# A graph layer on one core: first round, hole, first and last block rebuilt, and four rows that follow one another on each partition of an early base unit

## The chip, the cores and the metric

One core of one Trainium2 chip. The metric is the device time of one execution in microseconds; the time before is the median of three runs.

## The reference

A layer over a graph of N = 10000 nodes with H = 512 features and E = 5000 edges, each with 128 attributes. dst is sorted, src isn't.

```python
row, col = (edge_index[0], edge_index[1])                 # src, dst
edge_feature = silu(edge_rbf @ We1 + be1) @ We2 + be2
msg = edge_feature * x[col]
agg = segment_sum(msg, row, num_segments=N_NODES)
h = x + (silu(agg @ Wn1 + bn1) @ Wn2 + bn2)
out = layernorm(x + h)                                     # over the 512 features
```

All in float32. A node without an outgoing edge has agg = 0, so its row is layernorm(2x + r) with one row r that all such nodes share. At most 5000 nodes have edges.

## The kernel before, in words

Float32 products are made of three matmuls: each operand is split into a high part (rounded) and a low part (the difference), and hi·lo + hi·hi + lo·hi are summed in PSUM.

**First half: 10 rounds of 4 tiles** (m, j), tick 4m + j, of 125 edges each. edge_attr of a round is loaded (`load_attr`, L245), turned by four transposes (`turn_attr`, L687), split into attr_T_hi on ACT (`split_attr`, L501) and attr_T_lo on DVE (`attr_low`, L950). `layer1` (L695) makes four chunks of the hidden layer, `hidden` (L507) applies silu on ACT, twice (the rounded part and the whole), `hidden_low` (L954) the difference on DVE. `layer2` (L710) makes a tile's edge features with 13 matmuls into one of two z_banks, the last of them the bias be2. `message` (L959) on DVE multiplies them with rows of x that POOL gathered (`gather_dst`, L344, four gathers a round, two rounds ahead), and `scatter_msg` (L384) on POOL writes the messages to msg_rows in DRAM, sorted by src. `sent_by` (L220) says how many scatters have gone by a tick: 2·(tick − 5), until it has caught up with tick.

**The sort by src** runs beside it on all engines: one-hot tables of each edge's node (`edge_hots`, L945), counts of all nodes (`all_counts`, L730, 40 matmuls), a running sum up_to over nodes on DVE (L1192), and start_of from it (L1142). Then, in 11 sort slots (`sort_slot`, L223), `places` (L744), `pairs` (L760), `find` (L768) on TensorE find each edge's place: ACT copies pairs out, POOL clears the pairs that aren't earlier (`earlier_only`, L377, an affine_select), and find of slot n is done in slot n + 1. `index_tables` (L1042) turn places into index lists in ticks 22 to 30. `shared_row` (L797) makes r.

**Base units.** The 10000 rows of x are also normalised as 2x + r for all nodes without edges: 20 units u of 512 rows (the last has 272), in a ring of four buffers. LOAD_TICK (L50) gives the tick in which SP loads a unit, and L52 how many ticks later each step comes: sums and two bn_stats on DVE (`base_step`, L1003), squares of two tiles (L543) and the normalising (L563) on ACT, the power −1/2 on POOL (L410), the store. Units below PLAIN, the first eleven, are stored by SP in one plain DMA (L285); the nine behind them by POOL, tile by tile, with indices that leave out the nodes that have edges (L417). A load waits until the store of the unit four before has landed (`wait_base_landed`, L186). In `base_step` of SP (L267):

```python
x[u * M:u * M + full * P, :].rearrange("(k p) h -> p k h", p=P)
```

partition p holds rows p, 128 + p, 256 + p and 384 + p of the unit, 2 KB pieces each.

**The hole and the second half.** When the last scatter has landed, `load_msgs` (L250) loads the first 512 sorted rows in four chunks of columns, `turn_msgs` (L872) transposes them, `scan` (L1208) on DVE adds up equal nodes, `split_agg` (L622) on ACT and `agg_low` (L1220) on DVE split the result. Then 10 blocks of 512 edges: `layer3` (L886) column by column into two y_banks, `update` (L630) silu on ACT, `update_low` (L1226), `layer4` (L901) tile by tile into three banks, `out_sum` (L1238) adds 2x + bn2 on DVE, statistics (two tiles by squares on ACT, `square_out` L649, two by bn_stats), `rstd_out` (L445) on POOL, `shift_out` (L1271), `norm_out` (L642) on ACT, `scatter_out` (L454). The last block takes its tiles in the order 3, 0, 1, 2 and normalises them in three groups (`groups_in_second`, L217).

Each engine runs its instructions in the order of this program; waits are on semaphores. Engine, line and names are those of the listing.

## Time and profile before

| | us |
|---|---|
| median of three runs | 490.21 (488.44 to 491.43) |
| the profiled execution's own time | 485.52 |
| its span (first to last instruction) | 483.8 |
| TensorE busy | 432.9 (89%) |
| VectorE (DVE) busy | 360.4 (75%) |
| ScalarE (ACT) busy | 283.2 (59%) |
| GpSimd (POOL) busy | 279.8 (58%) |
| granted clock of TensorE, mean over the span | 0.966 of full |

The span begins with the first instruction of the profile. Round 2 begins at 62.95, tile (5,1) at 124.06; the last matmul of the first half's tiles ends at 205.34, the first transpose of the second half starts at 216.66, layer 4 of the first block at 234.79. In rows of the trace, a time comes first, then the duration; PE is TensorE, SPq SyncE's own DMA queue; tile names are cut to their first words (be_parts is be2_parts, bn_row is bn2_row, rstd and shift keep theirs). "[2.13 <-DVE start_of L1142]" is idle time before the instruction, and what ended it.

### The profile page before, as it was taken

How to read it: one execution, taken by the hardware profiler on the slowest of the kernel's cores; microseconds unless marked ns; L12 is line 12 of the kernel's file. 1: busy time of each engine (PE TensorE's matmuls, PEld its weight loads, DVE VectorE, ACT ScalarE, POOL GpSimd, SP SyncE). 2: the span in 40 equal slices, each digit the busy share in tenths (PEclk: the TensorE clock that was granted, in tenths of full speed). 3: DMA queues.
4: the chain of work that ended last, by engine and by line, in shares of the span. 5: the costliest groups of instructions: out<-in, count | busy, mean ns of one | idle time of the engine just before them, and what ended most of it. 6: DMA issues, size and time to landing. Idle time of an engine off the chain costs nothing.

```text
span 483.8 us, 6603 instructions
## 1 busy us (share of the span) xinstructions
PE 432.9 (89%) x2155; PEld 347.5 (72%) x2155; DVE 360.4 (75%) x846; ACT 283.2 (59%) x505; POOL 279.8 (58%) x265
## 2 busy tenths in 40 slices
PE   3898999999999988908999899899999998999950
PEld 2586888888887766606888688688888887888830
DVE  2985468788999984326688969797999896978440
ACT  4343536678766765704356575676858677684630
POOL 4834586758865687417224255836677748726361
PEclk9998999999999999967999999999999999999985
DMA  5475578579978899979673334663549443302120
GB/s 178 136 202 155 158 198 251 167 235 306 285 238 301 268 288 358 303 202 374 256 269 112 123 124 165 222 238 108 186 166 327 165 158 123 124 33 101 43 89 22
DMA packets 53594, 93.81 MB, mean 194 GB/s; under 512 B 16184, under 2 KB 18240, under 8 KB 53560
## 3 DMA queue, kind: packets, MB, share of 16 engines
q1 hardware_dynamic: 26116, 48.25, 30.0%
q0 software_dynamic: 27024, 44.60, 29.0%
q10 hardware_dynamic: 420, 0.54, 0.4%
q8 instruction: 17, 0.28, 0.2%
q14 instruction: 17, 0.14, 0.1%
HBM read 57.98 MB, written 40.96 MB: 205 GB/s over the span
## 4 chain that ended last, share of the span: by engine, by line
PE 41%; DVE 5%; ACT 3%; issue 2%; DMA 2%; POOL 1%; POOLq 0%; DVEq 0%; ACTq 0%; SPq 0%
PE y_bank L893 6%; PE y_bank L898 6%; PE y_bank L894 6%; PE z_bank L909 4%; PE z_bank L914 4%; PE z_bank L910 4%; PE s_bank L882 3%; PE s_bank L909 2%; PE s_bank L914 2%; PE s_bank L910 2%; DMA msg_rows<-rows,pos_int 1%; DVE act_lo L939 1%; DVE agg_T L1216 1%; ACT squares L543 1%; ACT base L563 1%
## 5 line engine op out<-in xcount | busy, mean ns | idle before, releaser
L939 DVE TENSOR_TENSOR act_lo<-silu,act_hi 128x500 fp32r<-128x500 f32 (+2 forms) x80 | 52.7, 673 | 36.2 <-ACT silu L639 31.7
L720 PE MATMUL z_bank<-we_lo,act_hi 128*125 128x512 f32 x160 | 66.1, 413 | 3.9 <-DVE rows L965 2.0
L350 POOL DMA_INDIRECT rows<-in_x,dst_int x40 | 54.2, 1355 | 26.2 <-issue 10.7
L893 PE MATMUL y_bank<-act_hi,wn_lo 128*128 128x512 f32 (+1 forms) x160 | 63.0, 394 | 5.6 <-ACT silu L639 4.7
L389 POOL DMA_INDIRECT msg_rows<-rows,pos_int x40 | 53.7, 1344 | 18.5 <-DVE rows L965 8.3
L458 POOL DMA_INDIRECT out_rows<-rows,store_index x40 | 42.9, 1073 | 35.9 <-ACT rows L646 26.7
L721 PE MATMUL z_bank<-we_hi,act_hi 128*125 128x512 f32 x160 | 63.4, 396 | 0.0
L894 PE MATMUL y_bank<-act_hi,wn_hi 128*128 128x512 f32 (+1 forms) x160 | 62.2, 389 | 0.0
L563 ACT ACTIVATE base<-base,base_shift,base_rstd 128x512 f32<-128x512 f32 (+1 forms) x79 | 59.4, 810 | 4.6 <-DVE base_shift L1038 4.6
L627 ACT ACTIVATE act_hi<-agg_T 128x512 fp32r<-128x512 f32 (+1 forms) x40 | 24.9, 622 | 53.2 <-DVE agg_T L1216 53.0
L400 POOL DMA_INDIRECT rows<-in_x,own_index x40 | 41.3, 1032 | 21.6 <-issue 21.3
L514 ACT ACTIVATE act_hi<-y_bank,be_col 128x500 fp32r<-128x500 f32 x40 | 27.2, 679 | 43.0 <-PE y_bank L708 28.6
L1216 DVE TENSOR_TENSOR_SCAN agg_T<-mask,agg_T,s_bank 128x512 f32<-128x512 bf16 (+1 forms) x36 | 44.0, 1242 | 5.1 <-PE s_bank L882 5.0
L725 PE MATMUL z_bank<-we_hi,act_lo 128*125 128x512 f32 x160 | 45.5, 399 | 2.1 <-DVE act_lo L939 1.7
L965 DVE TENSOR_TENSOR rows<-z_bank,rows 125x512 f32<-125x512 f32 x40 | 27.5, 687 | 22.1 <-PE z_bank L728 21.6
L637 ACT ACTIVATE act_hi<-y_bank,bn_col 128x512 fp32r<-128x512 f32 (+1 forms) x40 | 27.0, 674 | 28.3 <-PE y_bank L898 27.6
L909 PE MATMUL z_bank<-wn_lo,act_hi 128*128 128x512 f32 (+1 forms) x108 | 43.4, 402 | 0.0
L417 POOL DMA_INDIRECT out_rows<-base,base_index x35 | 37.5, 1072 | 10.1 <-issue 9.9
L898 PE MATMUL y_bank<-act_lo,wn_hi 128*128 128x512 f32 (+1 forms) x160 | 42.4, 387 | 0.0
L910 PE MATMUL z_bank<-wn_hi,act_hi 128*128 128x512 f32 (+1 forms) x108 | 42.3, 392 | 0.0
L451 POOL TENSOR_TENSOR out_rstd<-out_var,minus_half 128x4 f32<-128x4 f32 (+2 forms) x12 | 13.7, 1143 | 46.9 <-DVE out_var L1268 46.9
L893 PEld LDWEIGHTS y_bank<-act_hi,wn_lo 128*128 128x128 f32 x160 | 30.4, 190 | 13.3 <-ACT silu L639 6.0
(183 smaller groups left out, 1058.6 us busy)
## 6 DMA issues: line engine op xcount, KB each, us to landing
base<-in_x SPq DMA_DIRECT2D x19, 1024.0 KB, 7.7
out_rows<-base SPq DMA_DIRECT2D x11, 1024.0 KB, 11.9
msgs<-msg_rows SPq DMA_DIRECT2D x8, 1024.0 KB, 9.5
attr<-in_edge_attr SPq DMA_DIRECT2D x9, 250.0 KB
base<-in_L_gnn_We SPq DMA_DIRECT2D x4, 256.0 KB, 7.3
base<-in_L_gnn_Wn SPq DMA_DIRECT2D x1, 1024.0 KB, 5.3
msgs<-in_L_gnn_Wn SPq DMA_DIRECT2D x1, 1024.0 KB, 7.9
msgs<-msg_rows SPq DMA_DIRECT2D x4, 256.0 KB, 3.6
```

What stands on the lines that cost most here:

```text
L350: pool.indirect_dma_start(out=rows[0:RP, xd_slot(m), j, :], out_offset=None, in_=x, in_offset=bass.IndirectOffsetOnAxis(ap=dst_int[:, J * ...
L389: pool.indirect_dma_start(out=msg_rows[:, :], in_=rows[0:RP, xd_slot(m), j, :], in_offset=None, out_offset=bass.IndirectOffsetOnAxis(ap=po ...
L563: nc.scalar.activation(t, t, ACT.Identity, bias=base_shift[0:n, u % 2, k:k + 1], scale=base_rstd[0:n, u % 2, k:k + 1]).then_inc(s["base_ro ...
L720: pe.matmul(bank, hi[:, k, :], we2_lo[:, k, :], start=(k == 0), stop=False)
L721: pe.matmul(bank, hi[:, k, :], we2_hi[:, k, :], start=False, stop=False)
L893: pe.matmul(bank, wn1_lo[:, k, w], act_hi[:, 0, k, e], start=(k == 0), stop=False)
L894: pe.matmul(bank, wn1_hi[:, k, w], act_hi[:, 0, k, e], start=False, stop=False)
L898: mm = pe.matmul(bank, wn1_hi[:, k, w], act_lo[:, 0, k, e], start=False, stop=(k == C - 1))
L909: pe.matmul(bank, act_hi[:, 1, k, w], wn2_lo[:, k, :], start=(k == 0), stop=False)
L910: pe.matmul(bank, act_hi[:, 1, k, w], wn2_hi[:, k, :], start=False, stop=False)
L939: nc.vector.tensor_tensor(target, whole, high.bitcast(F32), ALU.subtract).then_inc(s[name], 1)
L1216: nc.vector.tensor_tensor_scan(agg_T[:, n % AGGS, w], mask[:, m % 2, w], s_bank[c % 2][:, w], agg_T[:, (n - C) % AGGS, M - 1:M] if m else ...
```

## The change

- **Attributes and biases.** edge_attr, be1 and bn1 reach the kernel in another memory layout: edge_attr as [128, 5000], be1 and bn1 as columns. `turn_attr` and the transposes of the biases are gone; ACT and DVE split the loaded block. Its first load is first on SP's queue; ACT's queue has be1, dst, bn1 only, be2 goes to SP.
- **Start and first rounds.** Five matmuls of ident on itself open TensorE's program. Layer 1 begins with hi·hi. DVE does tile 0's low parts first and the one-hot tables after them, one tile later each; the bias of tile 0 is added inside tile 1. The low parts of wn2, up_to and total move from the end of round 0 to round 1 behind `message(1, 0)`, all_counts behind tile (1,0), below behind tile (1,1), shared_row before (1,2). Sort slot 0 goes from (1,0) to (1,2), each other slot by two ticks. `sent_by` starts three ticks later. wn1 is loaded one round earlier.
- **Base units.** PLAIN is 10. In units below it partition p holds rows 4p to 4p + 3 of the unit, which follow one another in DRAM, in load and store. The ten late units have all tiles by squares on ACT, in two steps of two tiles, and one tick more to the store; nine of the ten have new load ticks.
- **The hole and block 0.** The first two chunks are turned, then each chunk is multiplied into four banks for all columns (`first_hi`) while the next is turned; the low parts follow column by column (`first_lo`), the silus after that. DVE does all four scans before the first agg_low.
- **Last block.** Each tile is its own group, with bn_stats, rstd, shift, norm and scatter.

POOL's program in rounds 1 to 3, before; L350 is a gather for the messages, L380 earlier_only, L389 a scatter of messages, L410 the pow of a base unit:

```order
L350 DMA rows<-in_x,dst_int 125x512 x8
L380 AFFINE_SELECT same_hi<-same_hi 125x500 x2
L389 DMA msg_rows<-rows,pos_int 5000x512 x4
L350 DMA rows<-in_x,dst_int 125x512 x4
L380 AFFINE_SELECT same_hi<-same_hi 125x500
L389 DMA msg_rows<-rows,pos_int 5000x512 x4
L380 AFFINE_SELECT same_hi<-same_hi 125x500
L389 DMA msg_rows<-rows,pos_int 5000x512 x2
L410 TENSOR_TENSOR base_rstd<-base_var,minus_half 128x4
L389 DMA msg_rows<-rows,pos_int 5000x512
L350 DMA rows<-in_x,dst_int 125x512 x4
L380 AFFINE_SELECT same_hi<-same_hi 125x500
```

and after, where these are L375, L405, L414 and L435:

```order
L375 DMA rows<-in_x,dst_int 125x512 x8
L405 AFFINE_SELECT same_hi<-same_hi 125x500
L375 DMA rows<-in_x,dst_int 125x512 x4
L405 AFFINE_SELECT same_hi<-same_hi 125x500
L414 DMA msg_rows<-rows,pos_int 5000x512 x2
L405 AFFINE_SELECT same_hi<-same_hi 125x500
L414 DMA msg_rows<-rows,pos_int 5000x512 x2
L435 TENSOR_TENSOR base_rstd<-base_var,minus_half 128x4
L414 DMA msg_rows<-rows,pos_int 5000x512 x2
L375 DMA rows<-in_x,dst_int 125x512 x4
L405 AFFINE_SELECT same_hi<-same_hi 125x500
L414 DMA msg_rows<-rows,pos_int 5000x512 x2
```

The scatters begin behind the third clearing instead of the second, and two stand between any two other steps.

TensorE's program from the running sum to the first sort slot, before; L838 is below, L841 turns total, L751 and L755 are places, L765 pairs, L741 turns the next one-hot tables, and L720 begins tile (1,1):

```order
L691 MATMUL y_bank<-ident,attr 128x125 x4
L838 MATMUL s_bank<-up_to,later 80x1
L841 MATMUL s_bank<-ident,total 128x80
L751 MATMUL s_bank<-start_of,ident_r 80x512
L755 MATMUL s_bank<-is_lo,is_hi 80x512
L755 MATMUL s_bank<-is_lo,is_hi 80x384
L755 MATMUL s_bank<-is_lo,is_hi 80x256
L755 MATMUL s_bank<-is_lo,is_hi 80x128
L765 MATMUL s_bank<-is_hi_T_bf 125x125 x4
L741 MATMUL s_bank<-ident_bf,is_hi 80x125 x4
L720 MATMUL z_bank<-we_lo,act_hi 125x512
```

and after, where L751 is the bias that ends tile (1,1), L860 below, L863 total, L719 to L725 layer 1 of round 2, and L827 to L829 the first of four parts of shared_row:

```order
L751 MATMUL z_bank<-be_parts,ones_r 125x512
L860 MATMUL s_bank<-up_to,later 80x1
L863 MATMUL s_bank<-ident,total 128x80
L719 MATMUL y_bank<-attr_T_hi,we_hi 128x500
L722 MATMUL y_bank<-attr_T_hi,we_lo 128x500
L725 MATMUL y_bank<-attr_T_lo,we_hi 128x500
L719 MATMUL y_bank<-attr_T_hi,we_hi 128x500
L722 MATMUL y_bank<-attr_T_hi,we_lo 128x500
L725 MATMUL y_bank<-attr_T_lo,we_hi 128x500
L827 MATMUL s_bank<-wn_hi,mid_lo 128x512
L828 MATMUL s_bank<-wn_lo,mid_hi 128x512
L829 MATMUL s_bank<-wn_hi,mid_hi 128x512
```

Tile (1,1) is now ahead of below, and layer 1 and shared_row come between it and the sort slot, which follows tile (1,2).

TensorE's program at the beginning of the second half, before; L811 is a mask, L882 the transposes of messages, L893, L894 and L898 layer 3:

```order
L811 MATMUL s_bank<-ident_bf,same_as_before 128x128 x4
L882 MATMUL s_bank<-ident,msgs 128x128 x16
L893 MATMUL y_bank<-act_hi,wn_lo 128x512
L894 MATMUL y_bank<-act_hi,wn_hi 128x512
L893 MATMUL y_bank<-act_hi,wn_lo 128x512
L894 MATMUL y_bank<-act_hi,wn_hi 128x512
L893 MATMUL y_bank<-act_hi,wn_lo 128x512
L894 MATMUL y_bank<-act_hi,wn_hi 128x512
L893 MATMUL y_bank<-act_hi,wn_lo 128x512
L894 MATMUL y_bank<-act_hi,wn_hi 128x512
L898 MATMUL y_bank<-act_lo,wn_hi 128x512 x4
```

and after, where L836 is the mask, L901 the transposes, L924 and L925 first_hi:

```order
L836 MATMUL s_bank<-ident_bf,same_as_before 128x128 x4
L901 MATMUL s_bank<-ident,msgs 128x128 x8
L924 MATMUL y_bank<-act_hi,wn_lo 128x512
L925 MATMUL y_bank<-act_hi,wn_hi 128x512
L924 MATMUL y_bank<-act_hi,wn_lo 128x512
L925 MATMUL y_bank<-act_hi,wn_hi 128x512
L924 MATMUL s_bank<-act_hi,wn_lo 128x512
L925 MATMUL s_bank<-act_hi,wn_hi 128x512
L924 MATMUL z_bank<-act_hi,wn_lo 128x512
L925 MATMUL z_bank<-act_hi,wn_hi 128x512
L901 MATMUL s_bank<-ident,msgs 128x128 x4
```

Two chunks are turned instead of four before the first product, and a chunk's products go to all four banks before the next is turned.

The core of the diff:

```diff
-    EARLY_UNITS = 11
-    LOAD_TICK = [5 + 5 * u // 2 if u < EARLY_UNITS else HALF_TIME + 1 + 7 * (u - EARLY_UNITS) // 2
-                 for u in range(UNITS)]
-    LOAD, STATS, VAR, POW, SHIFT, NORM, STORE = 0, 3, 5, 5, 6, 7, 9
-    PLAIN = sum(tick + STORE < HALF_TIME for tick in LOAD_TICK)
+    PLAIN = 10
+    LOAD_TICK = [5 + 5 * u // 2 if u < PLAIN else HALF_TIME + 1 + 29 * (u - PLAIN) // 10 for u in range(UNITS)]
+    STEPS = ({"load": 0, "stats": 3, "second": 4, "var": 5, "shift": 6, "norm": 7, "late": 8, "store": 9},
+             {"load": 0, "stats": 3, "second": 4, "third": 5, "var": 6, "shift": 7, "norm": 8, "late": 9, "store": 10})
...
         def groups_in_second(m):
-            return [slice(0, J)] if m < BLOCKS - 1 else [slice(0, 2), slice(J - 1, J), slice(2, J - 1)]
+            return [slice(0, J)] if m < BLOCKS - 1 else [slice(j, j + 1) for j in tiles_of(m)]
 
         def sent_by(tick):
-            return max(0, min(tick, 2 * (tick - 5)))
+            return max(0, min(tick, 2 * (tick - 8)))
 
         def sort_slot(m, j):
-            if (m, j) == (1, 0):
+            if (m, j) == (1, 2):
                 return 0
-            n = 2 * m - 1 if j == 1 else 2 * m if j == J - 1 else -1
+            n = 2 * m - 2 if j == 1 else 2 * m - 1 if j == J - 1 else -1
             return n if 0 < n <= ROUNDS else None
+
+        def u_bank(m, c):
+            return (y_bank[0], y_bank[1], s_bank[3], z_bank[1])[c] if m == 0 else y_bank[c % 2]
...
             def load_attr(m):
-                need(sp, "attr_T_mm", m - 1)
-                sp.dma_start(attr[:, m % 2, :, :], edge_attr.rearrange("(p t) r -> p t r", t=RT)[:, J * m:J * m + J, :]
-                             ).then_inc(attr_in[m % 2], 16)
+                need(sp, "attr_T_lo_ready", m - 1)
+                sp.dma_start(attr[:, m % 2, :], attr_T[:, EW * m:EW * m + EW]).then_inc(attr_in[m % 2], 16)
...
+                    if u < PLAIN:
+                        sp.dma_start(base[:, u % RING, :, :], x[u * M:u * M + M, :].rearrange("(p k) h -> p k h", k=J)
+                                     ).then_inc(base_in[u % RING], 16)
...
                     sp.wait_ge(s["base_rows"], J * (u + 1))
-                    sp.dma_start(out[u * M:u * M + M, :].rearrange("(k p) h -> p k h", p=P),
+                    sp.dma_start(out[u * M:u * M + M, :].rearrange("(p k) h -> p k h", k=J),
                                  base[:, u % RING, :, :]).then_inc(base_plain[u % RING], 16)
...
-                    if m == ROUNDS - 2 and j == J - 1:
-                        sp.wait_ge(s["store_index_ready"], 1)
+                    if m == ROUNDS - 3 and j == J - 1:
+                        sp.wait_ge(s["pos_ready"], ROUNDS)
                         sp.dma_start(wn1_raw, wn1.rearrange("(c p) n -> p c n", p=P)).then_inc(s["wn1_in"], 16)
...
+                if m == 1:
+                    for c in range(C):
+                        dve.wait_ge(s["wn2_high"], c + 1)
+                        low(wn2_lo[:, c, :], wn2_raw[:, c, :], wn2_hi[:, c, :], "wn2_low")
...
+                    dve.wait_ge(s["total_mm"], 1)
+                    nc.vector.tensor_tensor_scan(up_to[:, :], ones[0:HI, :], s_bank[1][0:HI, 0:P], zero_col[0:HI, 0:1],
+                                                 ALU.mult, ALU.add).then_inc(s["up_to_ready"], 1)
...
+            def first_hi(k):
+                pe.wait_ge(s["agg_hi_ready"], k + 1)
+                for c in range(C):
+                    w = slice(P * c, P * c + P)
+                    pe.matmul(u_bank(0, c)[:, :], wn1_lo[:, k, w], act_hi[:, 0, k, :], start=(k == 0), stop=False)
+                    pe.matmul(u_bank(0, c)[:, :], wn1_hi[:, k, w], act_hi[:, 0, k, :], start=False, stop=False)
...
             def layer4(m, j):
                 idx = J * m + tiles_of(m).index(j)
                 need(pe, "z_ready", idx - 2)
+                if 0 < idx < 3:
+                    pe.wait_ge(s["u_silu"], C)
...
-            turn_msgs(0, range(C))
+            turn_msgs(0, range(0, 2))
             pe.wait_ge(s["wn1_low"], C)
+            for k in range(C):
+                first_hi(k)
+                if k + 2 < C:
+                    turn_msgs(0, range(k + 2, k + 3))
...
             for c in range(C):
                 scan(0, c)
-                if c:
-                    agg_low(0, c - 1)
-            agg_low(0, C - 1)
+            for c in range(C):
+                agg_low(0, c)
```

## Rows read from the trace of the kernel before

**Rows 1.** Windows; window, us, busy (instructions) of PE, PEld, DVE, ACT, POOL; clock; DMA; GB/s

```profile
25.57:62.95 37.38, 35.25 (x215) 28.64 (x214) 21.37 (x47) 16.20 (x30) 17.20 (x15) 0.95 0.57 161
62.95:124.06 61.11, 61.11 (x352) 49.69 (x349) 49.49 (x166) 42.44 (x81) 44.28 (x39) 1.00 0.80 240
124.06:205.34 81.28, 77.69 (x387) 59.51 (x386) 65.01 (x175) 54.99 (x97) 54.70 (x42) 1.00 0.90 291
216.66:234.79 18.13, 16.68 (x72) 13.27 (x73) 9.26 (x12) 6.92 (x12) 12.79 (x12) 0.84 1.01 374
```

**Rows 2.** TensorE's waits: us in total, times, longest

```profile
PE y_bank L691 <- DMA attr<-in_edge_attr: 7.0, 1, 7.0
PE y_bank L893 <- ACT silu L639: 4.7, 3, 1.6
...
PE z_bank L720 <- ACT act_hi L514: 2.0, 2, 1.6
```

**Rows 3.** Timeline of TensorE in tile 0: start, us, instruction [idle before]

```profile
20.19 0.50 PE L725 MATMUL z_bank<-we_hi,act_lo 128*125 128x512 f32 x1 [0.44 <-DVE act_lo L939]
```

**Rows 4.** The chain that ended last: start, us, what

```profile
206.53 7.17 DMA msg_rows<-rows,pos_int
```

**Rows 5.** Timeline of all engines at the end

```profile
464.60 1.07 PE L914 MATMUL z_bank<-wn_hi,act_lo 128*128 128x512 f32 x4
...
467.14 0.69 DVE L1248 SCALAR_TENSOR_TENSOR rows<-rows,z_bank 128x512 f32<-128x512 f32 x1
...
468.88 0.15 DVE L1268 TENSOR_SCALAR out_var<-out_mv 128x1 f32<-128x1 f32 x1
...
470.66 0.59 POOL L451 TENSOR_TENSOR out_rstd<-out_var,minus_half 128x1 f32<-128x1 f32 x1
...
473.09 1.01 POOL L458 DMA_INDIRECT out_rows<-rows,store_index  x1 [0.67 <-issue]
```

**Rows 6.** Timeline of POOL, gathers of round 1 and 2 and a pow

```profile
20.86 2.27 POOL L350 DMA_INDIRECT rows<-in_x,dst_int  x1 [0.68 <-DMA rows<-in_x,dst_int]
...
25.32 1.21 POOL L350 DMA_INDIRECT rows<-in_x,dst_int  x1 [0.30 <-issue]
...
37.48 1.74 POOL L350 DMA_INDIRECT rows<-in_x,dst_int  x1 [8.79 <-DMA rows<-in_x,dst_int]
...
90.08 1.07 POOL L410 TENSOR_TENSOR base_rstd<-base_var,minus_half 128x4 f32<-128x4 f32 x1
```

**Rows 7.** Timeline of DVE around the first sort slot

```profile
35.55 0.47 DVE L1192 TENSOR_TENSOR_SCAN up_to<-ones,zero_col,s_bank 80x128 f32<-80x128 f32 x1 [1.61 <-PE s_bank L734]
...
36.84 2.50 DVE L939 TENSOR_TENSOR wn_lo<-base,wn_hi 128x512 fp32r<-128x512 f32 x4
...
39.71 0.69 DVE L965 TENSOR_TENSOR rows<-z_bank,rows 125x512 f32<-125x512 f32 x1
```

**Rows 8.** Timeline of TensorE, a block of edge_attr

```profile
65.81 0.40 PE L728 MATMUL z_bank<-be_parts,ones_r 128*125 128x512 f32 x1
66.05 0.59 PE L691 MATMUL y_bank<-ident,attr 125*128 125x125 f32 x4
```

**Rows 9.** Timeline of TensorE, the first sort slot

```profile
41.48 0.56 PE L751 MATMUL s_bank<-start_of,ident_r 80*80 80x512 f32 x1 [2.13 <-DVE start_of L1142]
```

**Rows 10.** SP's waits: us in total, times, longest

```profile
SPq L188 <- DMA out_rows<-base: 72.1, 7, 12.8
```

**Rows 11.** Timeline of DVE, the late base unit

```profile
187.64 0.69 DVE L997 SCALAR_TENSOR_TENSOR base<-base,row_half 128x512 f32<-128x512 f32 x1 [6.44 <-DMA base<-in_x]
```

**Rows 12.** The page's costliest groups: busy, mean ns | idle before, releaser

```profile
L389 POOL DMA_INDIRECT msg_rows<-rows,pos_int x40 | 53.7, 1344 | 18.5 <-DVE rows L965 8.3
```

**Rows 13.** DMA issues: count, median us from issue to landing

```profile
rows<-in_x,dst_int POOLq DMA_INDIRECT x40, 7.5
...
out_rows<-rows,store_index POOLq DMA_INDIRECT x40, 2.8
```

**Rows 14.** Timeline of ACT in the second half

```profile
274.24 0.72 ACT L543 ACTIVATE squares<-base,base_centre 128x512 bf16<-128x512 f32 x1 [3.76 <-DVE base_centre L1013]
```

More of the change, by code:

```diff
@@ L16, with gnn_kernel @@
 FAR = 16384
-def gnn_kernel(nc, x, src, dst, edge_attr, we1, be1, we2, be2, wn1, bn1, wn2, bn2, out):
+def gnn_kernel(nc, x, src, dst, attr_T, we1, be1, we2, be2, wn1, bn1, wn2, bn2, out):
     N, H = x.shape
-    E, R = edge_attr.shape
+    R, E = attr_T.shape
     assert R == P and H == 4 * P and N < FAR
@@ L267, in base_step @@
             def base_step(tick):
-                u = unit_at(tick, LOAD)
+                u = unit_at(tick, "load")
                 if u is not None:
@@ L411, in base_step @@
                                             ).then_inc(s["base_rstd_ready"], 1)
[L412 removed]
+                u = unit_at(tick, "store")
                 if u is not None and u >= PLAIN:
@@ L816, in _ @@
             pe.wait_ge(s["pool_const"], 8)
[L817 to L821 removed]
+            for _ in range(5):
+                pe.matmul(s_bank[0][:, 0:P], ident[:, :], ident[:, :], start=True, stop=True)
+            pe.wait_ge(s["we_hi"], 1)
             for c in range(C):
@@ L827, in _ @@
                     layer2(m, j)
-                    if j == 0 and more:
-                        turn_attr(m + 1)
                     if j == 2 and more:
@@ L1310, in _ @@
                     agg_low(m + 1, 2)
+                else:
+                    out_variance(m, 0)
                 out_sum(m, second)
+                if not more:
+                    out_variance(m, 1)
                 bias_rows(m, third)
```

431 lines of the change are left out of this document (228 added, 203 removed).

## The prediction

> **What bounds the kernel now.** I read the windows by stage first, then TensorE's waits, then short timelines where it waits, then SP's waits and the DMA issues. TensorE streams nearly everywhere: the stretch from round 2 into round 5 is 61.11 us long and it is busy for all of it [rows 1]. So time is to be had only where it does work that can go, where it waits, and where it runs at the lower clock. The places: the start, in which it waits 7.0 us for edge_attr and then 2.0 and 0.44 us inside the first tile [rows 2, 3]; rounds 0 and 1, with 37.38 − 35.25 = 2.1 us idle and a granted clock of 0.95 [rows 1]; rounds 5 to 9, 81.28 − 77.69 = 3.6 us idle [rows 1]; the hole between the halves, in which the last scatter takes 7.17 us to land [rows 4]; the second half, 4.7 us in three waits for silu [rows 2]; and the tail, from the end of the last matmul at 464.60 + 1.07 = 465.67 to the issue of the last scatter at 473.09, 7.4 us [rows 5].
>
> **The change part by part** (gains in us, plus is faster). The profiled execution took 485.52 with a span of 483.8; the median of the runs is 490.21, 4.7 above it. The sum is made on the span and carried over to the median unchanged.
>
> *Start, to the third tile of round 0* (25.57, an edge in [rows 1]). The 2.4 us that TensorE waits inside tile 0 come from DVE, which takes two rounds of one-hot tables and the be2 parts among tile 0's low parts. The change puts tile 0's chain ahead of these: 2.4. The attribute block no longer goes through TensorE and a PSUM bank, the bias transposes go, and its load is first on SP's queue, with 128 rows instead of 125. As TensorE waited for the old load until 7.0 [rows 2], I take layer 1 as 2 us earlier, bounds 0 and 3 (ACT's and DVE's split of the block stays). That would be 4.4. But the third tile needs tile 0's multiply, which needs round 0's gathers: they landed just ahead of POOL's next gather, 20.86 less 0.30 for its issue, 20.56 [rows 6]; with 0.69 for the multiply [rows 7] that is 21.25, so at most 25.57 − 21.25 = 4.3 while the gathers land as they do. **+4.3**, bounds 1 and 5.5.
>
> The Trainium skill ("DMA: Bandwidth & Descriptors", section "Why a DMA increments its semaphore by 16 and not by 1") says that a transfer is spread over the largest number of engines up to 16 that divides its slowest dimension; worked out from that, five for 125 rows and sixteen for 128. The trace agrees so far as the old load came late. By this rule the block would land sooner still, 3 us instead of 2, and the sum stays, since the gathers cap it.
>
> *Rounds 0 and 1*, to 62.95. The four transposes of a block show 0.59 us; matmuls show 0.40 and start 0.24 apart, so 0.16 of it lies under the next, and 0.43 goes [rows 8]; one block lies here: +0.4. The wait of 2.13 for start_of [rows 9] goes, since the sort's first slot moves two tiles back: +2.1. The clock of 0.95 over 37.38 us is 1.9 us lost at the lower of the two levels (1.2 against 2.4 GHz), which stands around that wait. A new wait comes in its place: up_to is now summed after the multiply of tile (1,0) and after the low parts of wn2, and TensorE wants it after tile (1,1). That chain on DVE is 0.69 for the multiply, 0.63 for attr_low (a quarter of the four differences of 2.50, which are as large), 2.87 from 36.84 to 39.71 (those four and bn2) and 0.47 for the scan, 4.7 [rows 7]. It can't begin before the gathers of round 1 land, which was at 37.2 (POOL waits 8.79 for them and issues at 37.48), 16.6 after those of round 0 [rows 6]. With round 0's some 1 us earlier, as dst is no longer loaded behind the attributes, and no attribute load in old form beside them, I take 35.7, and so 40.4 for up_to. TensorE gets there at 37.2: the start of the old wait, 41.48 − 2.13 = 39.35 [rows 9], less 4.3 from the start, less 0.8 (four transposes and two small matmuls), plus 2.96 for tile (1,1), 13 matmuls of 0.228. So −3.2: nothing if the gathers land 3.2 earlier, −4.7 if they land where they did. Behind TensorE's waiting matmul stand layer 1 of round 2 and tile (1,2); ACT's silus wait for them and nobody else. With such a wait I count half of the lost clock as kept, +0.9, bounds 0 and 1.9. Sort slot 2 leaves this stretch for the next; it is the same work and stays out of both. Together **+0.2**, bounds −2 and 4.4.
>
> *Rounds 2 to 9*, to 205.34. Seven more blocks of transposes: 7 × 0.43 = +3.0. The idle 3.6 us: SP waits 72.1 us in seven waits for a base store to land before it may load into its ring of four [rows 10]; DVE then waits 6.44 us for a late unit, with the multiplies queued behind it [rows 11]. The change has ten early units instead of eleven, so the load and sums of the eleventh leave this stretch. I take the idle time as gone, +3.6, bounds 0 and 6.4. Against it: the scatters start three ticks later and then go two per tick until they have caught up, and POOL does them in one queue with the gathers, the base's pow and the masking of sort pairs, for which TensorE's find waits. Between the pairs of slot 2 and the find that needs the pairs of slot 5 stand 12 scatters, 8 gathers, 3 pows and 3 selects: 20 × (1.34 + 0.30) + 6 × 1.07, the selects counted like pows, = 39.2 [rows 6, 12]; the 40 scatters made POOL wait 8.3 us for multiplies, 12 of them 2.5 of it, 41.7 [rows 12]. TensorE needs eight of 13 ticks of 61.11 us, less two blocks of transposes, 36.7 [rows 1]. Late by 2.5 to 5.0, middle −3.8, bounds 0 and −8.3 (all of that wait falling here). Together **+2.8**, bounds −5 and 9.
>
> *The hole.* POOL has caught up by tick 16, wn1 is loaded one round earlier and the eleventh unit's store is gone, so the last scatter has the queues nearly to itself. It took 7.17 [rows 4]; the nearest quiet one, a scatter of out rows of the same width, takes 2.8 [rows 13]. Bounds 0 and 4.4. I take 4.5 for it, nearer to the quiet row: **+2.7**.
>
> *Block 0 of the second half*, 18.13 us at a clock of 0.84 [rows 1]. The new order multiplies chunk k into four banks as soon as chunk k is scanned: 48 matmuls of layer 3 (10.9), 24 transposes (some 2) and 2.6 ahead of the first is 15.5, a gain of 2.6 at most. But the four silus, which stood between the columns, now come one behind another and layer 4 waits some 1.3 for the last, and the lower clock at the start takes 0.7 (both my estimates). **+0.6**, bounds −1.5 and 2.6.
>
> *Second half.* Ten late units instead of nine, all four tiles of each as squares on ACT: DVE loses two bn_stats a unit and ACT gains two squares of 0.72 [rows 14]. The three waits of 1.6 for silu [rows 2] fall where ACT has squares or norms of a unit ahead of silu. After the change four ticks, (4,1), (5,0), (7,1) and (8,0), have both there. I take four waits of 1.2 for three of 1.6: **0**, bounds −8 and 4.
>
> *Tail.* The last multiply began 1.47 us after the last matmul, since shifts that waited for POOL stood ahead of it on DVE; its variance was there at 469.03, and POOL's pow came at 470.66, 1.6 later, as two scatters stood ahead of it [rows 5]. With every tile by itself both gaps go, but for some 0.1 each: **+2.9**, bounds 1 and 4.
>
> The 8 KB pieces in which the base is now loaded and stored: **0**, from −9 (a rival below) to +3 (stores that land a little sooner).
>
> Sum: 4.3 + 0.2 + 2.8 + 2.7 + 0.6 + 0 + 2.9 + 0 = 13.5: a span of 470.3, a profiled execution of 472.0, a median of **477**.
>
> **The rivals.** *The new waits don't come.* POOL keeps up (3.8), up_to is ready (3.2, and 0.9 of clock), the last scatter is as quick as the row beside it (1.7) and block 0 gains in full (2.0): 11.6 more, **465**. For it: POOL is busy for 44.28 of 61.11 us in rounds 2 to 5 [rows 1]. Against it: that room is spread out, and the burst is not.
>
> *The big pieces crowd out the gathers.* A gather lands in 7.5 us [rows 13]. The gathers issued at the end of one round are for the round after the next; with 18.8 for a round (four ticks of 4.70), 6.6 for four issues and 7.5 to land, 4.7 is slack. If landing doubles, TensorE loses 2.8 a round, in three rounds with a load and a store beside the gathers 8.4: **485**. Against it: SP's loads and stores lie beside the gathers already. The Trainium skill (the same page, section "Queues, rings and completion order") has each engine take turns between its queues a packet at a time, so that larger packets would make the others wait longer. No row here shows that yet.
>
> *ACT becomes late in the second half.* Squares have waited 3.76 us for DVE there, with silu behind them [rows 14]. If eight ticks stall for 1.6 instead of three, it costs 8: **485**.
>
> *Slower.* The ring of four makes base stores part of a chain: seven waits, 10.3 us each, one after another [rows 10]. If stores in 8 KB pieces land later by d, the base falls back by 7d, and DVE and TensorE with it. From d = 13.5 / 7 = 1.9 the whole gain is gone; at d = 3 the kernel is 21 − 13.5 = 7.5 slower than before, **498**. Against it: the bytes are the same, in a quarter as many pieces.
>
> **How the numbers follow.** Forecast 0.46 (own range 470 to 483), no new waits 0.22, crowded gathers 0.16, ACT 0.10, slower 0.06. About 1% is what a measurement of this kernel can tell from no change: 485.3 and 495.1. The first two are faster; the two at 485 lie on the line, half each. So faster 0.81, same 0.13, slower 0.06. The range, 465 to 488, holds the forecast, half of the first rival and nearly all of the two at 485: 0.8.
>
> **What would show it.** Right: the third tile starts at about 21.3; TensorE waits some 3 us for up_to near 37; it waits for masked pairs in round 3 or 4; no wait of 6 us for a base load; the last scatter lands in under 5; 4.5 us from the last matmul to the last issue. Wrong: gathers or stores that land later than before, silu waits of over 5 us in all in the second half, or a POOL that is never late.

## The result, and the profile after

| | before | after |
|---|---|---|
| median, us (four executions each, on one chip) | 489.32 (488.08 to 491.43) | 478.22 (476.87 to 488.73) |
| ratio | | 0.975, 95% interval 0.971 to 0.980 |
| profiled execution, us | 485.52 | 476.79 |
| its span | 483.8 | 475.1 |

The kernel is faster by 2.5%; this ratio is taken without the slow execution of 488.73. The profile of after is that of its second measurement (the first experiment below); the first profiled execution took 488.73 and is returned to with wn1. Between the two profiles the gain is 8.7 us, between the medians 11.1.

Put together by stage, from the start of each in the two traces (us, gain is plus; the sort slot that moved out of round 1 into round 2, 1.9 of matmuls, is counted where it was before):

| stage | forecast | measured |
|---|---|---|
| start, to tile (0,2): 25.57 to 20.34 | +4.3 | +5.2 |
| rounds 0 and 1, to tile (2,0): 62.95 to 51.65 | +0.2 | +4.2 |
| rounds 2 to 9, to the end of the tiles: 205.34 to 201.66 | +2.8 | −5.7 |
| hole, to the first transpose of messages: 11.32 to 9.86 | +2.7 | +1.5 |
| block 0, to its layer 4: 18.13 to 19.09 | +0.6 | −1.0 |
| second half, to the end of the last matmul: 230.88 to 232.16 | 0 | −1.3 |
| after the last matmul: 18.1 to 12.3 | +2.9 | +5.8 |
| sum | 13.5 | 8.7 |

Windows of after with the same edges as [rows 1], and below them the stretch behind the longest wait of after:

```profile
20.34:51.65 31.31, 30.98 (x191) 25.26 (x189) 22.12 (x38) 14.69 (x28) 13.22 (x10) 1.00 0.64 193
51.65:121.62 69.97, 62.42 (x335) 50.35 (x333) 47.81 (x168) 42.85 (x83) 53.37 (x45) 0.95 0.77 227
121.62:201.66 80.04, 77.98 (x394) 60.20 (x393) 63.02 (x172) 51.30 (x92) 53.27 (x41) 1.00 0.89 277
211.52:230.61 19.09, 17.77 (x73) 14.08 (x73) 8.55 (x10) 5.93 (x10) 11.50 (x12) 0.77 1.03 372
...
105.80:112.25 6.45, 6.45 (x25) 5.42 (x26) 1.49 (x10) 1.99 (x3) 5.50 (x6) 0.59 0.95 219
```

Read it row by row against [rows 1]. The first stretch was 37.38 long at a clock of 0.95 and is now 31.31 at 1.00, with 0.3 idle. The second was busy for all of its 61.11; now 7.6 of 69.97 is idle. The third keeps 2.1 of its 3.6 us of idle time. The last runs at 0.77 instead of 0.84.

TensorE's waits after, which answer to [rows 2] and [rows 9]:

```profile
PE s_bank L901 <- DMA msgs<-msg_rows: 9.5, 1, 9.5
PE s_bank L800 <- issue: 7.5, 2, 5.2
PE y_bank L912 <- ACT silu L665: 4.3, 3, 1.6
PE s_bank L844 <- POOL later L366: 2.7, 1, 2.7
PE y_bank L725 <- DVE attr_T_lo L982: 2.1, 2, 1.1
PE y_bank L924 <- ACT act_hi L653: 1.2, 1, 1.2
PE z_bank L737 <- DVE rows L1009: 0.6, 1, 0.6
PE s_bank L860 <- DVE up_to L1201: 0.3, 1, 0.3
```

The 7.0 for edge_attr and the 2.1 for start_of are gone. The wait for up_to, for which the forecast set 3.2, is 0.3. New is the second row: L800 is the find of a sort slot, and what it waits for is not named ("issue"). POOL's timeline names it; the first two lines belong to the shorter wait, which ends at 81.53, the others to the longer one, which ends at 105.80:

```profile
74.58 1.63 POOL L375 DMA_INDIRECT rows<-in_x,dst_int  x1 [2.94 <-DMA msg_rows<-rows,pos_int]
...
80.78 0.66 POOL L405 TENSOR_SCALAR_AFFINE_SELECT same_hi<-same_hi 125x500 bf16<-125x500 bf16 x1
...
90.09 1.19 POOL L414 DMA_INDIRECT msg_rows<-rows,pos_int  x1 [0.20 <-issue]
...
96.42 2.32 POOL L435 TENSOR_TENSOR base_rstd<-base_var,minus_half 128x4 f32<-128x4 f32 x1
98.96 1.30 POOL L375 DMA_INDIRECT rows<-in_x,dst_int  x1 [0.23 <-issue]
...
105.06 0.64 POOL L405 TENSOR_SCALAR_AFFINE_SELECT same_hi<-same_hi 125x500 bf16<-125x500 bf16 x1
```

The clearing of pairs (L405) ends at 81.44 and 105.70; TensorE's find begins at 81.53 and 105.80. Both clearings stand behind a round's four gathers. The first four had waited 2.94 for scatters to land, the second four stand behind four scatters and a pow.

### The profile page after: what moved, and what is told of

Its sections match the earlier page's. It is cut to its first block, busy times and chain, and to the rows that moved or that the text cites. A ratio compares the mean times of both kernels' runs of the same rounds, so it can differ in the third digit from the quotient of the medians.

```text
span 486.9 us, 6598 instructions
## 1 busy us (share of the span) xinstructions
PE 438.2 (90%) x2123; PEld 351.9 (72%) x2123; DVE 349.4 (72%) x846; ACT 294.3 (60%) x541; POOL 285.4 (59%) x270
## 4 chain that ended last, share of the span: by engine, by line
PE 40%; DVE 6%; issue 3%; ACT 2%; DMA 2%; POOL 1%; POOLq 0%; DVEq 0%; SPq 0%; ACTq 0%
PE y_bank L912 5%; PE y_bank L913 5%; PE y_bank L917 5%; PE z_bank L945 4%; PE z_bank L950 4%; PE z_bank L946 4%; PE s_bank L901 3%; PE s_bank L945 2%; PE s_bank L950 2%; PE s_bank L946 2%; DMA msg_rows<-rows,pos_int 1%; DVE agg_T L1275 1%; DVE base L1041 1%; DVE out_stat L1318 1%; ACT base L587 1%
## 5 line engine op out<-in xcount | busy, mean ns | idle before, releaser
L375 POOL DMA_INDIRECT rows<-in_x,dst_int x40 | 53.7, 1343 | 25.2 <-issue 10.6
L414 POOL DMA_INDIRECT msg_rows<-rows,pos_int x40 | 53.4, 1336 | 25.1 <-DVE rows L1009 16.8
L738 PE MATMUL z_bank<-we_hi,act_hi 128*125 128x512 f32 x160 | 65.9, 412 | 0.0
L912 PE MATMUL y_bank<-act_hi,wn_lo 128*128 128x512 f32 (+1 forms) x144 | 56.5, 392 | 4.3 <-ACT silu L665 4.3
L480 POOL DMA_INDIRECT out_rows<-rows,store_index x40 | 40.5, 1012 | 29.5 <-ACT rows L672 20.5
L913 PE MATMUL y_bank<-act_hi,wn_hi 128*128 128x512 f32 (+1 forms) x144 | 56.2, 390 | 0.0
L425 POOL DMA_INDIRECT rows<-in_x,own_index x40 | 43.2, 1081 | 20.2 <-issue 20.2
L561 ACT ACTIVATE squares<-base,base_centre 128x512 bf16<-128x512 f32 (+1 forms) x59 | 42.0, 717 | 14.5 <-DVE base_centre L1050 14.5
L442 POOL DMA_INDIRECT out_rows<-base,base_index x39 | 43.1, 1105 | 11.6 <-issue 11.3
L435 POOL TENSOR_TENSOR base_rstd<-base_var,minus_half 128x4 f32<-128x4 f32 x20 | 23.4, 1170 | 37.3 <-DVE base_var L1089 36.9
L1041 DVE SCALAR_TENSOR_TENSOR base<-base,row_half 128x512 f32<-128x512 f32 (+1 forms) x59 | 38.4, 687 | 6.6 <-DMA base<-in_x 6.6
L917 PE MATMUL y_bank<-act_lo,wn_hi 128*128 128x512 f32 (+1 forms) x144 | 38.6, 390 | 0.0
## 6 DMA issues: line engine op xcount, KB each, us to landing
out_rows<-base SPq DMA_DIRECT2D x10, 1024.0 KB, 11.2
```

What stands on the lines that cost most here:

```text
L375: pool.indirect_dma_start(out=rows[0:RP, xd_slot(m), j, :], out_offset=None, in_=x, in_offset=bass.IndirectOffsetOnAxis(ap=dst_int[:, J * ...
L414: pool.indirect_dma_start(out=msg_rows[:, :], in_=rows[0:RP, xd_slot(m), j, :], in_offset=None, out_offset=bass.IndirectOffsetOnAxis(ap=po ...
L738: pe.matmul(bank, hi[:, k, :], we2_hi[:, k, :], start=False, stop=False)
L912: pe.matmul(bank, wn1_lo[:, k, w], act_hi[:, 0, k, e], start=(k == 0), stop=False)
L913: pe.matmul(bank, wn1_hi[:, k, w], act_hi[:, 0, k, e], start=False, stop=False)
L917: mm = pe.matmul(bank, wn1_hi[:, k, w], act_lo[:, 0, k, e], start=False, stop=(k == C - 1))
```

## The experiments

**The kernel after again.** No edit; it was run beside the slower ramp and the pieces of 2 KB.

> The changed kernel again, for a profile beside the other runs of this call. Theory (new waits of the prediction): TensorE waits for the masked pairs in rounds 3 or 4, 2 to 5 us in all, and for up_to about 1 to 3 us; the rival that POOL is never late expects no wait of TensorE for pairs above 0.5 us. Time 477 to 479 by both, as it has been measured.

Measured: 479.57 (476.79 to 486.47), ratio 0.978 (0.968 to 0.988). The waits for pairs are 7.5 and the wait for up_to 0.3 (rows above), the first longer and the second shorter than expected. DVE's timeline shows why up_to came in time, against [rows 7]:

```profile
32.12 0.69 DVE L1009 TENSOR_TENSOR rows<-z_bank,rows 125x512 f32<-125x512 f32 x1 [1.15 <-DMA rows<-in_x,dst_int]
32.73 0.67 DVE L982 TENSOR_TENSOR attr_T_lo<-attr,attr_T_hi 128x500 fp32r<-128x500 f32 x1
33.32 2.49 DVE L982 TENSOR_TENSOR wn_lo<-base,wn_hi 128x512 fp32r<-128x512 f32 x4
35.73 0.42 DVE L1196 TENSOR_SCALAR bn_row<-bn_row 128x512 f32<-128x512 f32 x1
36.18 0.48 DVE L1201 TENSOR_TENSOR_SCAN up_to<-ones,zero_col,s_bank 80x128 f32<-80x128 f32 x1
```

The chain from the multiply to the end of the scan is 4.54 long, 4.7 in the forecast. But the gathers of round 1 had landed by 32.1; the forecast took 35.7.

**The place of the clearing on POOL.** POOL clears the pairs of a round's last slot ahead of that round's four gathers instead of behind them.

```diff
-                    n = sort_slot(m, j - 1) if j else sort_slot(m - 1, J - 1)
+                    n = sort_slot(m, j - 1) if j else None
...
                     base_step(tick_of(m, j))
+                    if j == J - 1 and sort_slot(m, j) is not None and sort_slot(m, j) < ROUNDS:
+                        earlier_only(sort_slot(m, j))
```

> Changed kernel with one step of POOL moved: the clearing of the pairs of the slot behind tile (m,3) stands ahead of that round's four gathers instead of behind them and the scatters. Theory that the clearing came late because it stood behind scatters and gathers in POOL's queue: TensorE's two waits of 2.6 and 5.2 us for it go, with the lower clock that follows, 6 to 10 us faster than the changed kernel. Rival that the burst only moves the wait: gathers come late instead, and DVE and TensorE wait for rows, 0 to 3 us faster.

Measured: **471.23** (470.53 to 473.61), ratio 0.963 (0.957 to 0.970), 6 to 7 us below after (7.0 between the medians, 5.3 between the profiled spans, 475.1 and 469.8). POOL around the same place, and TensorE's first find behind its wait:

```profile
96.92 2.33 POOL L435 TENSOR_TENSOR base_rstd<-base_var,minus_half 128x4 f32<-128x4 f32 x1
99.23 0.62 POOL L405 TENSOR_SCALAR_AFFINE_SELECT same_hi<-same_hi 125x500 bf16<-125x500 bf16 x1
100.07 1.29 POOL L375 DMA_INDIRECT rows<-in_x,dst_int  x1 [0.21 <-issue]
...
110.92 1.05 POOL L435 TENSOR_TENSOR base_rstd<-base_var,minus_half 128x4 f32<-128x4 f32 x1
111.94 0.64 POOL L405 TENSOR_SCALAR_AFFINE_SELECT same_hi<-same_hi 125x500 bf16<-125x500 bf16 x1
```

```profile
112.68 0.30 PE L802 MATMUL s_bank<-start_of,is_hi_T 80*125 80x128 f32 x1 [3.01 <-issue]
```

Rounds 2 to 9, from tile (2,0) to the end of the tiles, as one window of this kernel:

```profile
53.06:197.26 144.20, 138.82 (x728) 108.43 (x725) 111.68 (x339) 94.13 (x173) 109.63 (x86) 1.00 0.85 263
```

The waits for pairs fall from 7.5 to 3.4, of which 3.0 stand in one place, behind the next clearing; and TensorE keeps the higher level behind it: a find matmul takes 0.30 there, 0.44 behind the 5.2 of after. The window is 144.20 long where after took 150.01 (51.65 to 201.66), so 5.8 of the loss in rounds 2 to 9 is back. It came from the order on POOL. It had two parts: the waits, and the lower clock behind the longer one. For the second, 6.45 us at 0.59 [the last window above] hold the end of a slot and one tile, which take 4.0 elsewhere in the same trace (117.63 to 121.62): 2.4 lost.

**A slower ramp of the scatters.** Three in two ticks instead of four.

```diff
-            return max(0, min(tick, 2 * (tick - 8)))
+            return max(0, min(tick, 3 * (tick - 8) // 2))
```

> Only the ramp of the scatters is changed: three in two ticks instead of two a tick until they have caught up, at tick 24 instead of 16. Theory that POOL's burst delays the masked pairs and with them TensorE's find: the waits for pairs in rounds 3 and 4 go, 2 to 4 us faster. Rival that POOL's waits lie under other work: same time within 1 us, and the waits for pairs stay or never were.

Measured: 481.42 (478.29 to 485.25), no gain over after. Three waits of 6.4 in all remain, the longest 2.9. That the ramp made the longest shorter isn't shown: the first profiled execution of after, with the full ramp, has three waits of 5.1 in all, the longest 2.9 too. The gathers and their place ahead of the clearing are the same.

**Pieces of 2 KB.** The early units are loaded and stored as before.

```diff
-x[u * M:u * M + M, :].rearrange("(p k) h -> p k h", k=J)
+x[u * M:u * M + M, :].rearrange("(k p) h -> p k h", p=P)
...
-out[u * M:u * M + M, :].rearrange("(p k) h -> p k h", k=J)
+out[u * M:u * M + M, :].rearrange("(k p) h -> p k h", p=P)
```

> Only the four following rows per partition are undone: early base units are loaded and stored in 2 KB pieces as before. Theory that the pieces are worth nothing: the median stays within 1.5 us of the changed kernel beside it, and base stores land in the same time within 1 us. Rival that 8 KB pieces crowd out gathers: 3 to 9 us faster than the changed kernel, gathers landing sooner. Rival that they help the ring of four: 1.5 to 5 us slower, SP waiting longer for stores.

Measured: 482.03 (478.56 to 484.89), span 476.8 against 475.1. The DMA issues and SP's waits, in 2 KB pieces and then after:

```profile
out_rows<-base SPq DMA_DIRECT2D x10, 1024.0 KB, 11.0
...
rows<-in_x,dst_int POOLq DMA_INDIRECT x40, 7.2
...
SPq L204 <- DMA out_rows<-base: 65.5, 6, 12.3
```

```profile
out_rows<-base SPq DMA_DIRECT2D x10, 1024.0 KB, 9.2
...
rows<-in_x,dst_int POOLq DMA_INDIRECT x40, 7.2
...
SPq L204 <- DMA out_rows<-base: 53.4, 6, 10.1
```

In this pair a store of 1 MB lands 1.8 sooner in 8 KB pieces, SP waits 12 us less, and the gathers land in 7.2 either way. Over all traces the stores' medians are 7.8 to 11.2 in 8 KB pieces and 11.0 to 11.9 in 2 KB pieces, those of the gathers 6.3 to 9.2 and 7.2 to 7.8. The spans differ by 1.7, less than the executions of one kernel do, so what the pieces are worth in time stays open. That they delay the gathers as a rule isn't seen; single gathers of round 8 come late in some executions with 8 KB pieces (see wn1 below), and one trace of this kernel can't tell whether 2 KB pieces would prevent it.

**Where wn1 lies, in three runs.** Layer 3 of blocks 1 to 8 has 48 matmuls a block. Their mean distance in the trace is 229.4 ns before and 234.2 after. edge_attr's new layout makes attr 96 bytes smaller on each partition (two blocks of 500 numbers instead of 512), so every buffer behind it starts 96 bytes earlier, wn1 among them. The first run put 32 unused bytes ahead of act_hi and 32 behind attr:

```diff
+        sb("pad_a", [P, 8])
...
         attr = sb("attr", [P, 2, EW])
+        sb("pad_b", [P, 8])
```

> Changed kernel with two unused tiles of 32 bytes a partition, behind base_centre and behind attr, so that act_hi, act_lo and attr_T stand at the same offsets modulo 64 bytes as before the change (the change made base_sum and base_centre 16 bytes longer each, attr 96 bytes shorter). Theory that layer 3, which streams act_hi and act_lo, became slower by that: its matmuls, 234 ns apart in the changed kernel and 229 before, are 229 again, 2.2 us less over 432 of them. Rival that something else slows them: still 234. Layer 4, which streams wn2, stays at 229 by both.

Measured: 484.4 in one execution, with a wait of 7.2 for attr_T_lo in it. Layer 3 stood at 232.3, and layer 4, at 229.4 before and after, rose to 233. The expectation had a wrong premise: act_hi hadn't moved in the change, and this edit moved it. So the spacing follows where operands lie; a miss for the edit. The second run puts exactly the missing 96 bytes behind attr, on top of the clearing first:

```diff
         attr = sb("attr", [P, 2, EW])
+        sb("pad_b", [P, 24])
```

> The kernel of e5_clear_first with 96 unused bytes per partition behind attr, so that wn1 (the weights of layer 3) begins at byte 208128 of a partition, as in the kernel before (208032 in the kernel after). Theory (layer 3's matmuls are slower because wn1 moved by 96 bytes): they stand 229 ns apart as before instead of 233 to 234, 432 of them lie behind block 0, so 2 us less than e5_clear_first: about 469 (467.5 to 470.5), second half from layer 4 of block 0 to the last matmul near 230.5 instead of 232. Rival (the spacing comes from something else that the change moved, such as the late base units beside layer 3): 233 ns as before, about 471. Both expect one wait for pairs of about 3 us, in slot 6.

Measured: 471.29 (470.91 to 472.46), the median of the clearing alone and not the 469 expected, span 469.2 against 469.8. One column of layer 3 is 12 matmuls from one row to the next, of the kernel before, of after, and of this one:

```profile
324.89 1.07 PE L898 MATMUL y_bank<-act_lo,wn_hi 128*128 128x512 f32 x4
...
327.63 1.07 PE L898 MATMUL y_bank<-act_lo,wn_hi 128*128 128x512 f32 x4
```

```profile
317.84 1.10 PE L917 MATMUL y_bank<-act_lo,wn_hi 128*128 128x512 f32 x4
...
320.65 1.10 PE L917 MATMUL y_bank<-act_lo,wn_hi 128*128 128x512 f32 x4
```

```profile
345.46 1.08 PE L920 MATMUL y_bank<-act_lo,wn_hi 128*128 128x512 f32 x4
348.21 1.08 PE L920 MATMUL y_bank<-act_lo,wn_hi 128*128 128x512 f32 x4
```

2.74, 2.81 and 2.75: 228, 234 and 229 ns for one. The cause is shown, the price was expected too high: it is 8 × 48 matmuls, not 432, by 4.8 ns, 1.8 us. From layer 4 of block 0 to the last matmul the stretch goes from 232.2 to 231.1, and the waits for silu grow by 0.4 to 4.7, as before. The third run has the 96 bytes and nothing else:

> The kernel after with the same 96 unused bytes and nothing else. Theory of the offset: layer 3 at 229 ns, layer 4 at 229 as in the kernel after, two waits for pairs of 7.5 us in all as in the kernel after, time some 2 us below it, 475 to 478. Rival: layer 3 at 233 ns and the time of the kernel after, 477 to 480.

Measured: 478.23 (475.56 to 484.03), layer 3 at 229.5. The time is that of after; 1 us can't be told at this spread.

**The last block alone.** The kernel before with the new last block (groups of one tile, bn_stats, order of scatters).

```diff
-            return [slice(0, J)] if m < BLOCKS - 1 else [slice(0, 2), slice(J - 1, J), slice(2, J - 1)]
+            return [slice(0, J)] if m < BLOCKS - 1 else [slice(j, j + 1) for j in tiles_of(m)]
```

> The kernel before with nothing but the new last block (each tile by itself). Theory: from the last matmul to the last scatter's issue 5.5 us instead of 7.4, as in the changed kernel, and the rest of the difference in the tail (POOL's drain, 10.7 us before and 6.7 after) doesn't come from the last block: drain stays above 9. Rival: the order of the last scatters sets the drain, and it is 6.7 here too, the span 5 to 6 us shorter.

Measured: 484.82 in one execution, span 483.1. From the last matmul to the last issue 7.13 instead of 7.42, not the 5.5 of after. The shift still came late:

```profile
461.18 0.88 POOL L417 DMA_INDIRECT out_rows<-base,base_index  x1 [0.30 <-issue]
...
463.76 1.11 POOL L451 TENSOR_TENSOR out_rstd<-out_var,minus_half 128x1 f32<-128x1 f32 x2
464.39 0.16 DVE L1278 SCALAR_TENSOR_TENSOR out_shift<-out_mv,out_rstd 128x1 f32<-128x1 f32 x1 [1.51 <-POOL out_rstd L451]
```

POOL was still storing the last late unit (L417) when the first tiles' variances were there (461.53). In the kernel after, eight of the ten late units load at other ticks (not nine, as said under the change), and the last of these stores is issued at 449.54. Its last rows are:

```profile
462.14 0.63 PE L950 MATMUL z_bank<-wn_hi,act_lo 128*128 128x512 f32 x2
...
463.86 0.16 DVE L1334 SCALAR_TENSOR_TENSOR out_shift<-out_mv,out_rstd 128x1 f32<-128x1 f32 x1 [1.52 <-POOL out_rstd L473]
463.94 0.69 DVE L1308 SCALAR_TENSOR_TENSOR rows<-rows,z_bank 128x512 f32<-128x512 f32 x1
...
465.68 0.15 DVE L1328 TENSOR_SCALAR out_var<-out_mv 128x1 f32<-128x1 f32 x1
465.93 0.56 POOL L473 TENSOR_TENSOR out_rstd<-out_var,minus_half 128x1 f32<-128x1 f32 x1 [0.88 <-DVE out_var L1328]
...
468.31 0.97 POOL L480 DMA_INDIRECT out_rows<-rows,store_index  x1 [0.61 <-issue]
```

**The order of block 0.** The kernel after with the old order of block 0: all four chunks turned first, then column by column, each agg_low behind the next scan.

```diff
-            turn_msgs(0, range(0, 2))
+            turn_msgs(0, range(C))
             pe.wait_ge(s["wn1_low"], C)
-            for k in range(C):
-                first_hi(k)
-                if k + 2 < C:
-                    turn_msgs(0, range(k + 2, k + 3))
...
-                    if m == 0:
-                        first_lo(c)
-                    else:
-                        layer3(m, c)
+                    layer3(m, c)
```

> Changed kernel with block 0 of the second half as before: four chunks turned, layer 3 column by column in two banks, low parts between the scans. Theory that the new order is no gain because TensorE starts it at the lower clock and layer 4 waits for the silus: from the first transpose to layer 4 it takes 18.1 us as before the change, against 19.1 now. Rival that the new order gains and something else in the changed kernel takes it back: over 20 us.

Measured: 478.9 in one execution, span 477.1. Its window, beside the fourth of after (19.09 at 0.77):

```profile
214.56:232.89 18.33, 16.81 (x73) 13.16 (x73) 9.27 (x12) 6.92 (x12) 12.86 (x12) 0.84 1.02 368
```

The old order is 0.8 shorter here, but that isn't the order. The other traces have the same stage; the shortest with the new order (clearing first) and the longest with the old one (combined with the slower ramp, below) are:

```profile
207.25:225.29 18.04, 16.72 (x72) 13.19 (x73) 8.55 (x10) 5.92 (x10) 11.69 (x12) 0.82 1.01 364
217.47:236.86 19.39, 18.15 (x72) 14.40 (x73) 9.27 (x12) 6.92 (x12) 12.41 (x12) 0.74 1.01 358
```

Nine traces with the new order lie between 18.0 and 19.1 at clocks of 0.82 to 0.77, five with the old one between 18.1 and 19.4 at 0.84 to 0.74. With either order the length goes with the granted clock; a gain or a loss by the order isn't seen.

**wn1 at its old place on SP's queue.** In the first profiled execution of after DVE waits 7.24 us for a gather of round 8, while the 1 MB load of wn1, one round earlier than before, lies beside those gathers.

```profile
187.40 0.69 DVE L1009 TENSOR_TENSOR rows<-z_bank,rows 125x512 f32<-125x512 f32 x1 [7.24 <-DMA rows<-in_x,dst_int]
```

```diff
-                    if m == ROUNDS - 3 and j == J - 1:
-                        sp.wait_ge(s["pos_ready"], ROUNDS)
+                    if m == ROUNDS - 2 and j == J - 1:
+                        sp.wait_ge(s["store_index_ready"], 1)
```

> Changed kernel with the load of wn1 (1 MB) back at its old place, end of round 8, where in the changed kernel it stands at the end of round 7 beside the gathers of round 8. Theory that this load crowds those gathers in some executions (they landed 16 us after the issue in one, 10 in another, and DVE waited 7 us for them): no wait of DVE for rows above 2 us in round 8, and the slow executions (484 to 489 us among 477s) are gone, all within 1% of their median. Against it the last scatters now share the queues with it: the hole 1 to 2.5 us longer. Rival that the load has nothing to do with it: slow executions as often, the wait in round 8 still there.

Measured over five rounds: 476.51 (473.19 to 482.0), ratio 0.971 (0.965 to 0.977), an interval that overlaps that of after. DVE's longest wait for gathered rows is 1.9, but the executions still spread over 9 us. The hole isn't longer: 9.7, and its last scatter takes 5.5.

The other profiles say more on the spread. Of nine with wn1 where after has it, four hold a wait of 6.9 to 7.7 for a gather of round 8 and took 484.0 to 488.7; one holds 4.5 and took 478.9; four hold at most 1.2 and took 470.9 to 478.6. So this wait goes with the long executions. The load of wn1 isn't the whole of it: with wn1 after round 6 (the last two runs below) DVE's longest wait is 0.9 in one and 4.2 in the other. And the three kernels that clear the pairs first and keep the ramp of after have no execution above 473.9 in twelve. Why the gather comes late stays open.

**All of it together, twice.** Clearing first, 32 bytes behind attr, the old order of block 0 and wn1 after round 6; then the same with the slower ramp. No edit in them is new.

> Changed kernel with four repairs: pairs cleared ahead of the gathers, 32 unused bytes behind attr (wn1 at a multiple of 64 bytes again), block 0 in the old order, wn1 loaded one more round earlier (end of round 6). Theory: 5 to 7 us from the clearing, 2.2 from layer 3 (matmuls 229 ns apart, not 234), 0.8 from block 0, so 467 to 470. If layer 3 stays at 234 ns the offset of its weights is not the reason.

Measured: 473.38 (471.79 to 473.84), ratio 0.966 (0.960 to 0.972): not below the clearing alone. 32 bytes leave layer 3 at 233 ns, the wait for pairs (3.1) is followed by a tile at the lower clock, 5.1 long, and the load of messages that TensorE waits for takes 5.5 where it took 2.9 with the clearing alone.

> As the kernel beside it, and scatters go three in two ticks until they have caught up. Theory that the last wait for cleared pairs (3.2 us in round 4 with the clearing alone) is POOL's load and not its order: it goes, 2 to 4 us faster than the one beside it. Rival: the wait moves to the later slots, same within 1 us.

Measured: 475.37 (472.02 to 482.41). The slower ramp gives nothing here either: the wait for pairs falls to 1.5, and DVE waits 7.4 in all for gathered rows. The best kernels are the two with the clearing first, 471.2 and 471.3.

## Why the prediction was right or wrong

The time was close, 478.22 for 477 and inside the range, and faster was right. Part of that is luck: the span fell by 8.7 instead of 13.5, and the median of before stands further above its profiled execution (4.7 in the forecast) than that of after (1.4). And misses cancel: one term was 8.5 too high, two were 4.0 and 2.9 too low. Step by step:

- **Start: right, sized 0.9 low.** The step that failed is the cap. It left the gathers of round 0 where they were while the start moved, though the dst they need was moved ahead too: POOL issues the first at 4.35 instead of 8.41, and DVE multiplies tile 0 at 18.0, not 20.6. Layer 1 begins 3.6 sooner (8.81 to 5.23), not 2. That is nearer to the 3 that the prediction set by the Trainium skill's rule ("DMA: Bandwidth & Descriptors", "Why a DMA increments its semaphore by 16 and not by 1"). But 3.6 isn't the load's gain. The load is issued at 0.79 in both kernels, first on ACT's queue before and first on SP's now; the old transposes waited for it until 6.97, and ACT splits the new block at 3.81. What layer 1 now needs last is the high part of We1, which ACT ends at 5.18. So no run here splits the 128 rows, the queue and the transposes, and the five opening matmuls were not tried alone.
- **Rounds 0 and 1: a term mis-sized by 4.** "I take 35.7" for the gathers of round 1 was wrong: they landed by 32.1. The wait of 3.2 became 0.3 and all of the lost clock came back, 1.9 instead of 0.9: 0.2 + 2.9 + 1.0 = 4.1 of the 4.2 measured. This half of the rival "the new waits don't come" happened.
- **Rounds 2 to 9: right in mechanism, mis-sized by 8.5.** POOL's burst was named, with round 3 or 4 as its place (the waits begin at 79.2 and 100.6, in rounds 3 and 4), at 3.8 with a bound of 8.3. It cost 7.5 in waits and 2.4 in clock in this trace, beyond the bound, since the forecast counted no clock there; in the first profiled execution of after the waits were 5.1, the longest 2.9. The reckoning from slot to slot took POOL's work as an even stream; what decided was that a clearing stands behind four gathers in a row. Of the 3.6 idle in rounds 5 to 9, 1.5 went: 3.0 + 1.5 − 7.5 − 2.4 = −5.4 of the −5.7 measured.
- **Hole: right, half the size.** The last scatter took 5.4 where 7.17 became 4.5 in the forecast. Of its three reasons wn1 isn't one: with wn1 back at its old place the scatter takes 5.5. The chain of after:

```profile
202.85 5.43 DMA msg_rows<-rows,pos_int
208.34 3.04 DMA msgs<-msg_rows
```

- **Block 0: a gain that wasn't there.** The "2.6 at most" set 15.5 of work at full speed against a stage of 18.13 that held 18.13 × 0.16 = 2.9 of lost clock [rows 1]; TensorE's idle time in it was 1.45 and is 1.32 after. The forecast put the lower clock at 0.7; the new order ran with 0.77 to 0.82, so 4.4 to 3.2 lost. The −1.0 of the table lies within what both orders show, 18.0 to 19.4, so its sign is no finding either.
- **Second half: 0 held for ACT, wrong for TensorE.** The silu waits are 4.3 for 4.7, so ACT was not late, nor was the rival about it. What no term had was the spacing of layer 3, 1.8.
- **Tail: 1.9 of the 2.9, and 3.9 that no term had.** Last matmul to last issue is 5.5, not 4.5. Of the two gaps that were to go, the one ahead of the pow went (the last variance ends at 465.83, the pow starts at 465.93). The other did not: the last multiply begins 1.17 behind the last matmul, 1.47 before, since a shift that waited 1.52 for POOL (463.86) still stands ahead of it on DVE. With the new last block alone it is 2.76, as POOL's stores of the late unit delay the pows. Behind the last issue the execution of before went on for 10.7 (473.09 to 483.8), that of after for 6.8 (468.31 to 475.1).
- **Big pieces: the rivals did not come, one isn't settled.** Gathers 7.2 instead of 7.5, stores 9.2 instead of 11.9 [rows 13]; with 2 KB pieces the gathers are at 7.2 too. The stores' median was above 11.9 in no trace, so the slower case had the sign wrong. The rule that engines take turns a packet at a time (the Trainium skill, "DMA: Bandwidth & Descriptors", "Queues, rings and completion order") shows no price in these medians. For crowded gathers speaks only the late gather of round 8 in some executions, whose cause is open.

## What to carry to other kernels

When work is moved into a queue that does several jobs in order, count from the instruction that another engine waits for back to the last one that was ready: four gathers ahead of a short masking step cost more than the average load of the queue tells, and moving that one step ahead of them was worth 6 to 7 us. Price a wait of TensorE with what the clock does behind it, and a gain at a stage's start with the clock that the stage has there. Before the same stage is compared in two single traces, look at the clock of each, and at as many other traces as there are. When a buffer's size changes, look at the distance between matmuls before and after: operands behind it move.
